# Two-layer graph network: adjacency, carry and attribute products of an edge group behind its V products, attribute sums in a PSUM bank of their own

## The chip, the cores and the metric

One Trainium2 chip, one of its cores. The metric is the device time of the whole program in microseconds, median over runs. TensorE (PE) multiplies and writes PSUM, the vector engine (DVE) and ScalarE (ACT) read PSUM, GpSimd (POOL) issues indirect gathers from DRAM, and SyncE (SP) issues the other transfers. Each engine works through its own queue in order; semaphores connect them.

## What is computed

Two graph layers over 6250 nodes with 128 features and 200000 edges `(src, dst)`, sorted by `dst`. The first layer is attention over the edges of each destination node, the second sums neighbours, with edge attributes of 128 columns in it.

```python
def _L0_gnn_ref(x, edge_index, W, att_src, att_dst, bias):      # called with h = relu(layernorm(x))
    xp = (x @ W).reshape(n, H, F)                                 # H = 4 heads, F = 32
    e = leaky_relu(a_s[src] + a_d[dst], 0.2)
    m = segment_max(e, dst);  e = exp(e - m[dst])
    denom = segment_sum(e, dst)
    msg = (e / denom[dst])[:, :, None] * xp[src]
    return relu(segment_sum(msg, dst).reshape(n, H * F) + bias)

def _L1_gnn_ref(x, edge_index, edge_attr, We, be, W1, b1, W2, b2):
    edge_agg = segment_sum(edge_attr @ We + be, dst)
    x_comb = concatenate([x, edge_agg], axis=-1)
    neigh = segment_sum(x_comb[src], dst)
    return relu((x_comb + neigh) @ W1 + b1) @ W2 + b2
```

## The kernel before

**Setup** (to about 135 us) writes a node table to DRAM (features times W, a logit per head and a one: 133 useful columns), and tables of destination logits and running peaks.

**The group loop** (87 groups, 136 to about 2410 us) is what the change touches. A group is 2304 edges: 128 partitions times J = 18 slots. Since edges are sorted, the destinations of a group lie in a window of 128 nodes. Groups are processed by a function `item(n, b, it)` on each engine, with buffers `b` alternating between two. For group n:

- GpSimd gathers table rows into `V[b]`, 18 indirect transfers (L816). `yield_to_chain` makes its slot 6 wait for `cback` of the group before, slot 8 for `mg`, slot 11 for `look`, and slots 14, 15 and 16 for the three parts of that group's V products.
- The vector engine copies the logits (L1638, behind the last gather), scans them for a running maximum by node (L1643), builds the one-hot window selection `selH` (L1477 with output `selb`) and continues the maximum over partition borders. For that, TensorE transposes `thru` (L1138), ScalarE copies it (`thruT`), TensorE transposes the tails of the scan (L1142), the vector engine scans those (L1651), and TensorE brings the result back (`cback`, L1144). This is the carry.
- `add_sums` (L1536) adds the sums of group n-1 to the state of its window, and the steps of `finish_...` and `newton_...` turn that state into the window's layer-1 input, interleaved with the chain of group n.
- The peaks go through the products `mg` (L1161) and `look` (lk, L1177) to become logits per edge (L1725 to L1737). ScalarE takes their exponential, the vector engine scales V in three parts (L1742).
- TensorE sums V over the edges of each node: the V products, 18 matmuls of 133 columns in fp32, each two instructions (L1194), in three parts, `sumV`. Between the second and third part lies `project_window(n - 1)` (L1113, L1114).
- The attribute sums `sumA` do the same with the 128 attribute columns, 18 matmuls, 36 instructions (L1133). They stand in the same PSUM bank as `sumV` (`pv[b]`, columns 133 to 260).
- The adjacency products (L1123 and L1125): a count matrix of source by destination for the second layer, 18 chunks per group. Product c goes to PSUM bank `pab[c % 3]` and has to wait until the copy of c-3 is out; `keep_adjacency` on ScalarE (L852 with output `xsb`) copies each at an offset read from `offs`. The marks from which they are made come from `edge_marks` on the vector engine (L1477 with output `tabb`), six slots at a time. L1125 of product c carries over slot c-1, with product 0 using slot 17 of the group before.

The order of the work is written out by hand in `item` of each engine. On TensorE before: carry of n, adjacency 15 to 17 of n-1, `mg`, adjacency 0 to 2, attribute sums 0 to 2, `look`, adjacency 3 to 5, attribute sums 3 to 17, window transposes of n-1, adjacency 6 to 8, V products, adjacency 9 to 14. ScalarE's copies stand in the matching places.

SyncE's `item` issues, in its order, the stores of the sums and the peaks, the index, peak and row loads, the attribute load of group n+2 (L453, waiting for `am_b`, the end of the attribute sums of n), the state load, and the stores of residual, projection and adjacency of n-1 (L526).

**The second layer** (from about 2436 us) multiplies the stored count matrix by the layer-1 input, 33 x 49 products of 384 columns (L1248). The change does not touch it.

## Time and profile before

| | |
|---|---|
| median of 3 runs | 2847.75 us (2842.62 to 2861.96) |
| the profiled execution | 2858.93 us, span 2857.1 us |
| TensorE matmul busy | 1976.5 us (69%), mean granted clock 0.792 |
| vector engine busy | 1783.3 us (62%) |
| GpSimd busy | 1680.0 us (59%) |
| ScalarE busy | 1074.5 us (38%) |
| DMA | 196 GB/s mean over the span |

No engine is busy all the time. The group loop is a ring of waits through all of them, so busy shares do not say what a move costs: one has to follow a turn of the ring. In the views below, a line is `start, duration, engine, source line, operation, output <- input, count [idle time before <- what ended it]`, in microseconds. PEld is the weight load of a TensorE instruction. A granted clock of 1.00 is 2.4 GHz and 0.50 is 1.2 GHz.

### The profile page before, as it was taken

The page shows a single profiled execution, that of the slowest core. Times are in us where ns is not written, and L with a number is a line of the kernel's source. Part 1 is how long each engine was busy: PE and PEld are TensorE (multiplying, and loading weights), DVE is VectorE, ACT ScalarE, POOL GpSimd, SP SyncE. Part 2 cuts the span into 40 slices and gives each one's busy share as a digit, 9 for nine tenths or more (in the row PEclk, how much of TensorE's full clock was granted, in tenths as well). Part 3 has the DMA queues.
Part 4 walks back from the last instruction along what each step waited for, and adds up shares of the span by engine and source line. Part 5 has one row for each costly group of instructions (what it writes and reads, how often), then busy time and mean ns, then how long its engine had stood idle before and what let it go on. Part 6 is the DMA issues. An engine that isn't in the chain of part 4 may idle for free.

```text
span 2857.1 us, 64216 instructions
## 1 busy us (share of the span) xinstructions
PE 1976.5 (69%) x16208; PEld 1633.0 (57%) x16208; DVE 1783.3 (62%) x6198; ACT 1074.5 (38%) x2295; POOL 1680.0 (59%) x1626
## 2 busy tenths in 40 slices
PE   3267667666766766676666667666766765899998
PEld 3155555555555554555555555555555554788887
DVE  6467667766766776677667767777776675311111
ACT  3044444444444444444444444444444443100000
POOL 4376777777777677777777777777777773000000
PEclk8677777777777777777777777777777777999999
DMA  9966666666666666666675666666666665666663
GB/s 177 132 189 182 192 210 210 176 198 211 186 189 209 202 187 195 211 197 186 205 209 176 198 210 201 182 205 211 195 180 211 211 182 186 233 221 219 212 223 135
DMA packets 276907, 560.29 MB, mean 196 GB/s; under 512 B 113395, under 2 KB 211139, under 8 KB 248081
## 3 DMA queue, kind: packets, MB, share of 16 engines
q1 hardware_dynamic: 226763, 444.37, 45.9%
q0 software_dynamic: 50112, 115.56, 19.7%
q8 instruction: 12, 0.20, 0.0%
q14 instruction: 20, 0.16, 0.0%
HBM read 382.53 MB, written 177.22 MB: 196 GB/s over the span
## 4 chain that ended last, share of the span: by engine, by line
PE 48%; issue 15%; DMA 14%; DVE 8%; POOL 5%; ACT 3%; SPq 3%; ACTq 1%; POOLq 1%; DVEq 1%
PE pv L1133 16%; DMA big<-table,idx 13%; PE pv L1248 9%; PE pv L1194 6%; POOL big L816 5%; PE pt L1248 4%; PE pt L1123 4%; ACT big L852 2%; PE pa L1123 2%; PE pa L1177 1%; ACT xsb L852 1%; PE pm L1142 1%; PE pm L1161 1%; ACTq L905 1%; DVE pre L1643 1%
## 5 line engine op out<-in xcount | busy, mean ns | idle before, releaser
L816 POOL DMA_INDIRECT big<-table,idx x1566 | 1646.8, 1052 | 679.2 <-issue 454.4
L852 ACT ACTIVATE xsb<-pt 128x343 f32 x1042 | 477.2, 458 | 971.5 <-PE pt L1125 685.3
L1133 PE MATMUL pv<-big 128*128 128x128 f32 x3132 | 487.2, 320 | 10.3 <-ACT big L852 10.2
L1133 PEld LDWEIGHTS pv<-big 128*128 128x128 f32 x3132 | 450.8, 229 | 48.8 <-issue 24.9
L1123 PE MATMUL pt<-tabb 128*128 128x343 bf16 x1042 | 392.6, 377 | 51.0 <-ACT xsb L852 51.0
L1194 PE MATMUL pv<-big 128*128 128x133 f32 x3132 | 390.7, 279 | 0.0
L1638 DVE COPY logit<-big 128x72 f32<-128x72 f32 x87 | 21.5, 248 | 574.6 <-DMA big<-table,idx 574.6
L1194 PEld LDWEIGHTS pv<-big 128*128 128x128 f32 x3132 | 367.9, 190 | 4.3
L1477 DVE TENSOR_TENSOR tabb<-iotah,keyp 128x2064 bf16<-128x2064 bf16 x261 | 321.9, 1233 | 0.0
L1142 PE MATMUL pm<-ident,pre 128*4 128x128 f32 x87 | 32.5, 374 | 394.4 <-DVE pre L1643 393.9
L1248 PE MATMUL pv<-big,xsb 128*128 128x384 bf16 (+1 forms) x1617 | 279.3, 330 | 18.6 <-DVE big L1779 18.6
L852 ACT ACTIVATE xsb<-pa 128x343 f32 x521 | 238.9, 458 | 90.3 <-ACT xsb L852 67.4
L1248 PEld LDWEIGHTS pv<-big,xsb 128*128 128x128 bf16 (+1 forms) x1617 | 230.4, 147 | 52.5 <-issue 21.5
L1742 DVE TENSOR_TENSOR big<-big,pm 128x768 f32<-128x768 f32 x261 | 233.5, 950 | 26.1 <-ACT pm L852 26.1
L1142 PEld LDWEIGHTS pm<-ident,pre 128*4 128x4 f32 x87 | 7.2, 82 | 411.9 <-DVE pre L1643 411.9
L1125 PE MATMUL pt<-tabb 128*128 128x49 bf16 x1041 | 221.9, 213 | 0.0
L1123 PE MATMUL pa<-tabb 128*128 128x343 bf16 x521 | 196.6, 377 | 24.8 <-ACT xsb L852 24.0
L1123 PEld LDWEIGHTS pt<-tabb 128*128 128x128 bf16 x1042 | 113.7, 109 | 134.6 <-ACT xsb L852 88.9
L852 ACT ACTIVATE big<-selb 128x2304 f32<-128x2304 bf16 x87 | 184.2, 2117 | 1.0 <-DVE selb L1477 1.0
L852 ACT ACTIVATE fhT<-pt,b1s 128x128 f32<-128x128 f32 (+1 forms) x49 | 18.0, 367 | 388.6 <-PE pt L1225 388.6
L1792 DVE TENSOR_TENSOR fy<-pa,fxw 128x128 f32<-128x128 f32 (+1 forms) x49 | 14.3, 292 | 227.1 <-PE pa L1232 227.1
L1161 PE MATMUL pm<-peaks,selb 128*128 128x13 bf16 x1566 | 56.4, 174 | 142.7 <-DVE peaks L1513 142.7
(289 smaller groups left out, 3016.1 us busy)
## 6 DMA issues: line engine op xcount, KB each, us to landing
adj<-xsb SPq DMA_DIRECT2D x87, 1568.0 KB, 6.5
big<-in_edge_attr_dram SPq DMA_DIRECT2D x87, 1152.0 KB
xsb<-adj SPq DMA_DIRECT2D x33, 1568.0 KB, 6.1
selb<-rel SPq DMA_DIRECT2D x87, 576.0 KB
tabb<-adj SPq DMA_DIRECT2D x16, 1568.0 KB, 6.1
big<-table,idx POOLq DMA_INDIRECT x1566
state<-sums SPq DMA_DIRECT2D x87, 130.5 KB
sums<-state SPq DMA_DIRECT2D x87, 130.5 KB, 2.3
```

The source lines that it names most:

```text
L816: pool.indirect_dma_start(out=V[b][:, j, 0:rows], out_offset=None, in_=table, in_offset=bass.IndirectOffsetOnAxis(ap=index[b][:, j:j + 1], ...
L852: return nc.scalar.activation(out_, in_, func, **kw).then_inc(s(name), 1)
L905: _, at = nc.values_load_multi_w_load_instructions(offs[0:1, bass.DynSlice(n * OW + lo, hi - lo)], engines=[mybir.EngineType.Activation], ...
L1123: ins = nc.tensor.matmul(pab[c % 3], ohl[:, c, :], ohk[:, c, 0:KW], start=True, stop=alone)
L1125: ins = nc.tensor.matmul(pab[c % 3][:, 0:NB], ohl[:, (c - 1) % J, :], ohc[:, (c - 1) % J, 0:NB], start=False, stop=True)
L1133: ins = nc.tensor.matmul(sumA[b], SEL[b][:, j, :], AT[b][:, j, :], start=(j == 0), stop=(j == J - 1))
L1142: nc.tensor.transpose(tailT, pre1[:, :, J - 1], ident[:, :]).then_inc(s("tailT_b"), 1)
L1161: ins = nc.tensor.matmul(mg, selH[:, j, :], peaks[:, j, :], start=(j == 0), stop=(j == J - 1))
L1194: ins = nc.tensor.matmul(sumV[b], SEL[b][:, j, :], V[b][:, j, 0:TAB], start=(j == 0), stop=(j == J - 1))
L1248: ins = nc.tensor.matmul(pay[k][0:rows, 0:NK * C], adjT[k][:, 0:rows, h], yb[:, h, :], start=(h == 0), stop=(h == NB - 1))
L1477: return v.tensor_tensor(to.rearrange("p j (w e) -> p j w e", e=2), v_in, at, ALU.is_equal)
L1742: v.tensor_tensor(v4, v4, wps[:, js, :].rearrange("p j (h a) -> p j h a", a=1) .to_broadcast([128, QUART, H, F]), ALU.mult).then_inc(s("vw ...
```

## The change

The adjacency and attribute work of a group moves behind the group's V products on TensorE: adjacency 0 to 8, all 18 attribute products, adjacency 9 to 17. ScalarE copies the 18 adjacency products in one piece at the end of its `item`. The attribute sums go to bank `pc`, a single buffer for both parities, and the vector engine adds them with an instruction of its own. The edge marks are made later by one step (0 in front of `look`, 1 and 2 at the end). SyncE issues the attribute load of n+2 at the end of its `item`.

```diff
--- before.py
+++ after.py
@@ -286,7 +286,7 @@
         mg = pm[:, 264:264 + NK * H + 1]
         lk = pa[0][:, 0:2 * NK * H * J].rearrange("p (j c) -> p j c", c=2 * NK * H)
         sumV = [pv[b][:, 0:TAB] for b in range(2)]
-        sumA = [pv[b][:, TAB:ST] for b in range(2)]
+        sumA = pc[:, 0:C]
         finT = pa[0][:, 0:2 * C]
         finY = pa[0][:, 256:256 + C]
         ptH = pt[0][:, :].bitcast(BF16)
@@ -561,8 +561,6 @@
                 if not last:
                     load_peak(n + 1, 1 - b, base_next)
                     load_rows(n + 1)
-                if ahead is not None:
-                    load_attributes(n + 2, b, ahead)
                 if before_first:
                     sp.wait_ge(s("tab_out"), 32 * (TAB_CHUNKS + 1))
                 load_sums(n, base)
@@ -572,6 +570,8 @@
                     store_projected(n - 2, base_of(n - 2))
                 if not before_first:
                     store_adjacency(n - 1, 1 - b)
+                if ahead is not None:
+                    load_attributes(n + 2, b, ahead)
 
             for b in range(2):
                 item(b, b, 0)
@@ -924,17 +924,12 @@
                 if not (isinstance(n, int) and n == 0):
                     act.wait_ge(s("tails_b"), n)
                 a(thruT[:, :], thruP, ACT.Copy, "thru_c")
-                if finish_before:
-                    keep_adjacency(n - 1, 1 - b, 15, 18)
                 after(act, s("sel_b"), n)
                 if not (isinstance(n, int) and n < 2):
                     act.wait_ge(s("vm_b"), n * QN - QN)
                 after(act, s("am_b"), n, 2)
                 a(SEL[b], selH, ACT.Copy, "selc_b")
-                if not is_extra:
-                    after_dma(act, s("adj_out"), n - 1)
-                    keep_adjacency(n, b, 0, 3)
-                else:
+                if is_extra:
                     after(act, s("look"), n, 1)
                     for r in range(3):
                         act.wait_ge(s("sttr"), n * 3 + (r + 1 - 3 * NG))
@@ -943,19 +938,17 @@
                 a(fold[b][:, :], fd[:, :], ACT.Exp, "fold_b")
                 if finish_before:
                     normalise_window(n - 1)
-                if not is_extra:
-                    keep_adjacency(n, b, 3, 6)
                 act.wait_ge(s("lks_b"), n * 5 + 5)
                 a(wps, lre[:, :, :], ACT.Exp, "wp_b")
                 a(V[b][:, :, C:C + H], lre[:, :, :], ACT.Exp, "w_b")
                 if finish_before:
                     evacuate_window(n - 1)
                 if not is_extra:
-                    keep_adjacency(n, b, 6, 15)
+                    after_dma(act, s("adj_out"), n - 1)
+                    keep_adjacency(n, b, 0, 18)
             act.wait_ge(s("offs_b"), 5)
             act.wait_ge(s("masks"), 11)
             groups(act, item)
-            keep_adjacency(NG - 1, 0, 15, 18)
             normalise_window(NG - 1)
             evacuate_window(NG - 1)
 
@@ -1130,7 +1123,7 @@
                 finish_before = not is_extra and not (isinstance(n, int) and n == 0)
                 def attribute_sums(lo, hi):
                     for j in range(lo, hi):
-                        ins = nc.tensor.matmul(sumA[b], SEL[b][:, j, :], AT[b][:, j, :],
+                        ins = nc.tensor.matmul(sumA, SEL[b][:, j, :], AT[b][:, j, :],
                                                start=(j == 0), stop=(j == J - 1))
                     return ins
 
@@ -1143,8 +1136,6 @@
                 after(pe, s("tails_b"), n)
                 nc.tensor.matmul(cback, tails[:, 0:128], ident[0:H, 0:H], start=True, stop=True)\
                     .then_inc(s("cback_b"), 1)
-                if finish_before:
-                    adjacency(n - 1, 15, 18)
 
                 after(pe, s("sel_b"), n)
                 if is_extra:
@@ -1160,13 +1151,6 @@
                 for j in range(J):
                     ins = nc.tensor.matmul(mg, selH[:, j, :], peaks[:, j, :], start=(j == 0), stop=(j == J - 1))
                 ins.then_inc(s("mg_b"), 1)
-                if not is_extra:
-                    adjacency(n, 0, 3)
-
-                after(pe, s("selc_b"), n)
-                pe.wait_ge(s(f"attr{b}"), it * 16 + 16)
-                after(pe, s("merged"), n, 2)
-                attribute_sums(0, 3)
 
                 pe.wait_ge(s("sh_b"), n * 5 + 5)
                 if is_extra:
@@ -1177,13 +1161,9 @@
                     ins = nc.tensor.matmul(lk[:, j, :], selT[:, j * 128:(j + 1) * 128], parts[b],
                                            start=True, stop=True)
                 ins.then_inc(s("look"), 1)
-                if not is_extra:
-                    adjacency(n, 3, 6)
-                attribute_sums(3, J).then_inc(s("am_b"), 1)
+
                 if finish_before:
                     transpose_window(n - 1)
-                if not is_extra:
-                    adjacency(n, 6, 9)
 
                 after(pe, s("w_b"), n)
                 for q in range(QN):
@@ -1195,9 +1175,14 @@
                                                start=(j == 0), stop=(j == J - 1))
                     ins.then_inc(s("vm_b"), 1)
                 if not is_extra:
-                    adjacency(n, 9, 15)
+                    adjacency(n, 0, 9)
+                after(pe, s("selc_b"), n)
+                pe.wait_ge(s(f"attr{b}"), it * 16 + 16)
+                after(pe, s("merged"), n, 1)
+                attribute_sums(0, J).then_inc(s("am_b"), 1)
+                if not is_extra:
+                    adjacency(n, 9, 18)
             groups(pe, item)
-            adjacency(NG - 1, 15, 18)
             transpose_window(NG - 1)
             project_window(NG - 1)
 
@@ -1532,8 +1517,11 @@
 
             def add_sums(n, b):
                 dve.wait_ge(s("vm_b"), n * QN + QN)
-                dve.wait_ge(s("ms_b"), n * 2 + 2)
-                v.tensor_tensor(state[:, :], state[:, :], pv[b][:, 0:ST], ALU.add).then_inc(s("merged"), 1)
+                dve.wait_ge(s("ms_b"), n * 3 + 2)
+                v.tensor_tensor(state[:, 0:TAB], state[:, 0:TAB], pv[b][:, 0:TAB], ALU.add).then_inc(s("ms_b"), 1)
+                after(dve, s("am_b"), n)
+                dve.wait_ge(s("ms_b"), n * 3 + 3)
+                v.tensor_tensor(state[:, TAB:ST], state[:, TAB:ST], sumA, ALU.add).then_inc(s("merged"), 1)
 
 
             def done(m, k):
@@ -1719,7 +1707,7 @@
                 between(newton_step, 2)
                 between(finish_shift)
                 if not is_extra:
-                    edge_marks(n, 1)
+                    edge_marks(n, 0)
 
                 after(dve, s("look"), n)
                 v.tensor_reduce(lks[:, :, :].rearrange("p j (g h) -> p (j g) h", h=H),
@@ -1742,9 +1730,8 @@
                     v.tensor_tensor(v4, v4, wps[:, js, :].rearrange("p j (h a) -> p j h a", a=1)
                                     .to_broadcast([128, QUART, H, F]), ALU.mult).then_inc(s("vw_b"), 1)
                 if not is_extra:
+                    edge_marks(n, 1)
                     edge_marks(n, 2)
-                    if not (isinstance(n, int) and n == NG - 1):
-                        edge_marks(n + 1, 0)
                 if is_extra:
                     rescale_state(n, b)
                     add_sums(n, b)
@@ -1752,7 +1739,6 @@
             dve.wait_ge(s("h_ready"), NQ)
             v.memset(xsb[:, 0:2 * ADW], 0.0).then_inc(s("masks"), 1)
             dve.wait_ge(s("masks"), 11)
-            edge_marks(0, 0)
             groups(dve, item)
 
             m = NG - 1
```

## Rows read from the trace of the kernel before

**Rows 1.** page, costliest groups: what, count, busy us, mean ns, idle us before, releaser

```profile
L816 POOL DMA_INDIRECT big<-table,idx x1566 | 1646.8, 1052 | 679.2 <-issue 454.4
...
L1638 DVE COPY logit<-big 128x72 f32<-128x72 f32 x87 | 21.5, 248 | 574.6 <-DMA big<-table,idx 574.6
...
L1142 PE MATMUL pm<-ident,pre 128*4 128x128 f32 x87 | 32.5, 374 | 394.4 <-DVE pre L1643 393.9
```

**Rows 2.** tile view of logit: ns min/median/max, first and last start us

```profile
L1638 DVE COPY logit<-big x87: 216/221/429, 136.7 to 2389.5; 128x72 f32<-128x72 f32 x87
```

**Rows 3.** timeline behind one group's V products: start us, duration us, what, idle before

```profile
1411.44 0.46 ACT L852 ACTIVATE xsb<-pt 128x343 f32 x1 [1.93 <-issue]
...
1412.69 1.53 PE L1194 MATMUL pv<-big 128*128 128x133 f32 x12
...
1414.05 0.31 PE L1123 MATMUL pt<-tabb 128*128 128x343 bf16 x1
...
1414.51 0.46 ACT L852 ACTIVATE xsb<-pt 128x343 f32 x1 [1.35 <-PE pt L1125]
...
1416.45 0.27 PE L1138 MATMUL pm<-ident,thru 128*4 128x128 f32 x1
...
1417.64 0.46 ACT L852 ACTIVATE xsb<-pt 128x343 f32 x1 [0.17 <-ACT xsb L852]
...
1417.99 0.25 ACT L852 ACTIVATE thruT<-pm 4x128 f32<-4x128 f32 x1
```

**Rows 4.** timeline, start of the next group's chain

```profile
1420.99 0.22 DVE L1638 COPY logit<-big 128x72 f32<-128x72 f32 x1 [6.46 <-DMA big<-table,idx]
...
1421.68 0.37 PE L1142 MATMUL pm<-ident,pre 128*4 128x128 f32 x1 [4.96 <-DVE pre L1643]
...
1422.79 0.28 DVE L1528 TENSOR_TENSOR state<-state,fold 128x128 f32<-128x128 f32 x1
...
1423.06 0.40 DVE L1651 TENSOR_TENSOR_SCAN tails<-thruT,pm 4x128 f32<-4x128 f32 x1
...
1423.39 0.39 DVE L1536 TENSOR_TENSOR state<-state,pv 128x261 f32<-128x261 f32 x1
```

**Rows 5.** timeline, the same group on to its V products

```profile
1426.84 0.65 PE L1161 MATMUL pm<-peaks,selb 128*128 128x13 bf16 x18 [1.63 <-DVE peaks L1513]
...
1432.07 0.60 DVE L1725 TENSOR_REDUCE lks<-pa 128x144 f32<-128x432 f32 x1
...
1434.01 2.68 DVE L1742 TENSOR_TENSOR big<-big,pm 128x768 f32<-128x768 f32 x3 [0.30 <-ACT pm L852]
...
1435.90 2.97 PE L1194 MATMUL pv<-big 128*128 128x133 f32 x24
...
1439.14 1.53 PE L1194 MATMUL pv<-big 128*128 128x133 f32 x12
```

**Rows 6.** timeline, mg product and attribute sums of the group before

```profile
1400.92 0.65 PE L1161 MATMUL pm<-peaks,selb 128*128 128x13 bf16 x18 [1.63 <-DVE peaks L1513]
...
1402.78 1.35 PEld L1133 LDWEIGHTS pv<-big 128*128 128x128 f32 x6 [0.59 <-issue]
...
1405.28 3.59 PE L1133 MATMUL pv<-big 128*128 128x128 f32 x30
```

**Rows 7.** windows: length, busy PE, PEld, DVE, ACT, POOL, then clock, DMA share, GB/s

```profile
1403.00:1404.00 1.00, 1.00 (x5) 1.00 (x6) 0.96 (x10) 0.74 (x2) 0.69 (x2) 0.50 0.61 67
...
1404.00:1405.00 1.00, 1.00 (x24) 0.88 (x23) 0.95 (x3) 0.65 (x3) 0.69 (x2) 0.59 0.25 15
...
1418.00:1419.00 1.00, 0.00 (x0) 0.00 (x0) 0.00 (x0) 0.24 (x2) 0.69 (x2) 0.73 0.85 306
...
1432.00:1433.00 1.00, 1.00 (x10) 1.00 (x10) 0.93 (x4) 0.78 (x2) 0.76 (x1) 0.94 0.75 227
```

**Rows 8.** timeline of SyncE's queue

```profile
1409.04 0.33 SPq L453 DMA_DIRECT2D big<-in_edge_attr_dram  x1
...
1413.69 0.33 SPq L526 DMA_DIRECT2D adj<-xsb  x1
```

## The prediction

> **What bounds the kernel now.** I read the page first: the costliest groups show the vector engine waiting 574.6 us before the copy L1638 for the last gather of a group, and TensorE waiting 394.4 us for the scan L1643 that follows it [rows 1]. The tile view of `logit` gives the rhythm: 87 groups, first and last copy at 136.7 and 2389.5 us, so 2252.8 / 86 = 26.2 us a group, and these 86 periods are 79% of the span [rows 2]. The rest (setup, and the second layer from about 2436 us) the change does not touch.
>
> GpSimd's gathers need 1646.8 + 454.4 us over 1566 instructions, 1.34 us each, 18 a group: 24.2 us [rows 1]. That is below 26.2, and GpSimd also waits for TensorE (slots 14 to 16 wait for the three parts of the V products of the group before). So what repeats is a loop through all engines, and I follow one turn of it in the timeline [rows 3 to 5]:
>
> - V products end at 1412.69 + 1.53 = 1414.22. Call that point T.
> - Behind T, TensorE does 6 adjacency products and the `thru` transpose, and is free after 1416.45 + 0.27, that is T+2.5; ScalarE has copied them and `thruT` by 1418.24, T+4.0 [rows 3].
> - The group's last gather lands and L1638 starts at 1420.99, T+6.8. TensorE has then been idle 4.96 us. The tails scan L1651 starts at 1423.06, **T+8.84** [rows 4].
> - From the scan to the end of the first third of the V scaling: 1434.01 + 2.68 / 3 = 1434.90: **11.84 us**. In this stretch the vector engine is never idle for long, it sets the pace (its `look` reduction starts at 1432.07 behind one set of edge marks) [rows 5].
> - From there to the end of the V products, 1439.14 + 1.53 = 1440.67: **5.77 us** [rows 5].
>
> Sum 26.45 us, near the mean of 26.2. The reader should see two things. The slack between T and L1638 is the only long idle time of TensorE. And the work that the change takes out of the 11.84 us (6 + 3 adjacency products, 18 attribute products) mostly lay there under the vector engine's chain, in time in which TensorE had nothing else to do.
>
> **The change part by part.** *Behind T* TensorE now has 18 adjacency products instead of 6 and all 36 attribute instructions (18 products, two instructions each) ahead of the next group's `thru` transpose; ScalarE has 18 copies ahead of its `thruT` copy. Both queues are in order, and the scan L1651 needs both. Step by step:
>
> 1. The first copy starts at T+0.3 as now (1414.51). Copies follow each other every (1417.64 − 1414.51) / 5 = 0.626 us, because each waits for the one before [rows 3]. There are three PSUM banks, so product c waits for copy c−3: product 8 starts when copy 5 ends, T + 0.3 + 5 × 0.626 + 0.46 = T+3.9. The attribute sums start at about T+4.1.
> 2. 36 attribute instructions at full clock: 3.59 / 30 = 0.12 us each [rows 6], 4.3 us, to T+8.4. ScalarE runs dry meanwhile (its 9 copies end at T+5.9).
> 3. Product 9 starts then; its copy follows 1414.51 − 1414.05 = 0.46 later [rows 3], T+8.8, and 9 copies end at T+8.8 + 9 × 0.626 = T+14.4.
> 4. Then 0.17 gap and 0.25 for `thruT`, 0.37 for the transpose L1142 [rows 3, 4], and the scan starts at **T+15.3**, 6.5 us later than now. The gather has long landed (T+6.8), and the vector engine has done its selection (L1477) in the wait, so the 2.07 us between L1638 and the scan vanish into it.
>
> Bounds of this term: no less than 18 × 0.626 + 0.3 + 0.8 = T+12.4 if the attribute sums hid completely behind copies (+3.6); no more than T+19.1 if they ran at half clock (0.225 each by the x6 row [rows 6], 3.8 us more). I take 15.3, since the order of the queue allows no overlap beyond three banks.
>
> *Between the scan and the scaled V.* The add of 261 columns (0.39 us, right behind the scan, ahead of the carry) becomes two; the 128-column operation L1528 takes 0.28 [rows 4], so 0.56 − 0.39, and a wait between: **+0.2** (0 to 0.3). One set of edge marks stays in front of `look`, now number 0. The work removed was TensorE's, behind the vector engine's chain: 0. What would be gained if it was not is at most the late start in the next term. The copy to `SEL` behind `thruT` still has 10 us before it is needed.
>
> *V products.* Today the attribute sums run right ahead of them, which does two things. It delays their start (1435.90 against 1434.90), and it brings the clock up: the granted clock is 0.50 in the slice 1403 to 1404 and rises within the next one (mean 0.59, so at about 1404.8), 3.9 us after TensorE became dense at 1400.9; in the next group it rises at the start of slice 1432 to 1433 (0.94), 5.2 us after 1426.8 [rows 5 to 7]. It falls back at 1418 to 1419, two us after TensorE went idle [rows 7]. So the level is 2.4 GHz for all V products today. Afterwards TensorE has only 18 small products twice and a few transposes between T+13 and the first scaled third, so I expect 1.2 GHz when V starts and a rise some 4.5 us (the mean of 3.9 and 5.2) into it. In 4.5 us 20 instructions at 0.225 pass, the other 16 at 2.97 / 24 = 0.124 take 2.0, and the window projection between them 0.5: **7.0 us** against 5.77, **+1.2**. Bounds: 4.8 at full clock throughout (−1.0, the late start of 1435.90 − 1434.90 gained), 36 × 0.225 + 0.7 = 8.8 if it rises only at the end (+3.0).
>
> *Queues.* SP: the attribute load of group n+2 moves behind the adjacency store and waits for `am_b` at T+8.4 (now issued at 1409.04, T−5.2). It is queued ahead of the next group's sum store, which itself waits for the add behind T+15.3, and of the peak store, later still: nothing waits for it, and the data has over a period. The adjacency store (now 1413.69) can go a little earlier [rows 8]. GpSimd: slot 6 waits for the carry product, now at T+16, slots 8 and 11 for mg and look; from T+16 on 8 gathers of 1.34 bring it to slot 14 near T+27, about when the V products start, and slots 16 and 17 follow T' with 7 us to spare before the next scan. Cost 0; without that cover each late us would count fully. ScalarE's 18 offset loads in one go (9 take 1.93 us today [rows 3]) lie beside the V products: 0. The marks for slots 12 to 17 wait for the first adjacency product (T+0.3) and end at T+2.5, when the vector engine only waits for the gather: 0.
>
> **Sum.** 6.5 + 0.2 + 1.2 = +7.9 us a group, a period of about 34.1. 86 × 7.9 = 679. The end of the last group grows by 8.5 (its window waits for the attribute sums at T+8.4) + 1.4: 10. The profiled execution took 2858.9 us, which gives 3548; the median of the runs is 11 us lower: 3537, so I predict **3540 us**.
>
> **Rivals.**
> - *The V products run at full clock* (chance 0.12). The dense stretch behind T is 13 us long, and if the level outlasts it or returns at once, the third term is −1.0 instead of +1.2: 86 × 2.2 = 189 less, about 3350 us. Against it: today's clock falls 2 us after TensorE goes idle. The Trainium skill, TensorE: Matmul & The Clock Gate, section on HAM oscillation, advises laying the products next to each other so that the engine stays warm; by that rule this change would be rewarded with this case. Today's trace shows full clock exactly where products stand dense ahead of V.
> - *The clock sinks in the copy-paced stretch* (0.12). With one product of 343 columns (0.31 us [rows 3]) and a small one every 0.626 us, TensorE is only part busy from T to T+4.1, a load that no row shows for long. The attribute sums then run at 0.225, +3.8 a group, 86 × 3.8 = 327 more, 3867 us, or about 3700 if it recovers halfway.
> - *The moved work is covered and the kernel gets faster* (0.03). The place is T to L1638. If TensorE and ScalarE were done by T+8.6, the collision of the last gathers with the attribute load gone and V starting 1.0 earlier, the loop would fall to GpSimd's own 24.2 us: 86 × 2.0 = 172 less, 2675 us. It decides at ScalarE's queue: 18 × 0.626 = 11.3 us is already over 8.6 before any attribute product.
> - *The gain in the chain just pays the tail* (0.03), within 1%: this would need 6 to 7 us back from the 11.84, of which TensorE's own work was a small part.
>
> **How the numbers follow.** Likeliest (0.70): 3540, with the V term between 6.7 and 8.8 and the tail give or take a us, 3430 to 3700. The range has to leave out no more than two in ten: 3400 to 3700 holds this case and the half-recovered part of the second rival. Faster by over 1%: 0.03; within 1% (about what a measurement of this kernel can tell from no change): 0.03; slower: 0.94.
>
> **What would show it.** L1638 no longer waits on the scan's path: the tails scan should start some 9 us behind L1638 instead of 2. The `thruT` copy should directly follow the 18th copy at T+14.4. Adjacency copies every 0.63 us in two blocks of nine with a gap of 3 us. V products in over 6.5 us with a clock of 0.50 at their start. GpSimd waiting long at slot 6 for L1144. I am wrong if the period is under 31 us, which would mean that the attribute sums or copies overlap, or if V starts at full clock.

## The result and the profile after

The changed kernel takes 3640.72 us (median of 10, 3639.48 to 3643.75) against 2855.07 us for the kernel before (10 runs, 2842.62 to 2867.03). The ratio is 1.2756, 95% interval 1.2732 to 1.2779: slower by 27.6%. The forecast was 3540, range 3400 to 3700. The profiled executions differ by 3643.25 − 2858.93 = 784 us.

The page of the changed kernel, engine totals first, then groups as line, engine, operation, output and inputs, count | busy us, mean ns | idle before, releaser:

```profile
PE 2246.4 (62%) x16208; PEld 1795.1 (49%) x16208; DVE 1820.2 (50%) x6285; ACT 1089.9 (30%) x2295; POOL 1668.9 (46%) x1626
...
L816 POOL DMA_INDIRECT big<-table,idx x1566 | 1635.6, 1044 | 1458.3 <-PE pm L1137 573.7
...
L1174 PE MATMUL pv<-big 128*128 128x133 f32 x3132 | 586.4, 364 | 135.5 <-DVE big L1730 135.5
...
L1126 PE MATMUL pc<-big 128*128 128x128 f32 x3132 | 449.7, 313 | 0.0
...
L1639 DVE TENSOR_TENSOR_SCAN tails<-thruT,pm 4x128 f32<-4x128 f32 x87 | 35.6, 409 | 782.0 <-PE pm L1135 782.0
```

The lines have moved: L1174 are the V products (before L1194), L1126 the attribute sums (before L1133), L1639 the tails scan (before L1651), L1135 the tail transpose (before L1142), L1626 the logit copy (before L1638). The long wait of the vector engine used to stand before the logit copy and end with a gather [rows 1]. The longest one now stands before the tails scan, 782.0 us, and ends with TensorE. GpSimd, which nothing held for long, now waits 573.7 us for the carry product L1137.

The tile view of `logit` gives the period, (3156.5 − 130.9) / 86 = 35.2 us against 26.2 [rows 2]. The stretch from the first copy to the last grows from 2252.8 to 3025.6 us; 773 of the 784 us are there:

```profile
L1626 DVE COPY logit<-big x87: 218/223/259, 130.9 to 3156.5; 128x72 f32<-128x72 f32 x87
```

One turn of the changed loop. L1730 scales V, L852 is the helper of ScalarE's copies, L1521 and L1524 are the two adds that replace the one of before. Timeline (start us, duration us, what, idle before):

```profile
1801.81 2.68 DVE L1730 TENSOR_TENSOR big<-big,pm 128x768 f32<-128x768 f32 x3 [0.30 <-ACT pm L852]
...
1802.82 5.69 PE L1174 MATMUL pv<-big 128*128 128x133 f32 x24 [1.60 <-DVE big L1730]
...
1808.84 1.53 PE L1174 MATMUL pv<-big 128*128 128x133 f32 x12
...
1810.67 0.46 ACT L852 ACTIVATE xsb<-pt 128x343 f32 x1 [8.44 <-PE pt L1118]
...
1814.56 4.26 PE L1126 MATMUL pc<-big 128*128 128x128 f32 x36
1815.08 0.22 DVE L1626 COPY logit<-big 128x72 f32<-128x72 f32 x1 [2.25 <-DMA big<-table,idx]
...
1815.77 0.46 ACT L852 ACTIVATE xsb<-pt 128x343 f32 x1 [0.18 <-ACT xsb L852]
...
1819.12 0.46 ACT L852 ACTIVATE xsb<-pt 128x343 f32 x1 [2.89 <-PE pt L1118]
...
1824.20 0.46 ACT L852 ACTIVATE xsb<-pt 128x343 f32 x1 [0.18 <-ACT xsb L852]
1824.67 0.27 ACT L852 ACTIVATE thruT<-pm 4x128 f32<-4x128 f32 x1
...
1825.56 0.41 DVE L1639 TENSOR_TENSOR_SCAN tails<-thruT,pm 4x128 f32<-4x128 f32 x1 [8.30 <-PE pm L1135]
1825.89 0.26 DVE L1521 TENSOR_TENSOR state<-state,pv 128x133 f32<-128x133 f32 x1
...
1826.25 0.29 DVE L1524 TENSOR_TENSOR state<-state,pc 128x128 f32<-128x128 f32 x1
```

TensorE's clock in the same V products, windows (length, busy PE, PEld, DVE, ACT, POOL with counts, then granted clock, DMA share, GB/s):

```profile
1803.00:1804.00 1.00, 1.00 (x5) 1.00 (x6) 1.00 (x2) 0.00 (x0) 0.69 (x2) 0.50 0.89 192
...
1808.00:1809.00 1.00, 1.00 (x9) 1.00 (x8) 0.00 (x0) 0.00 (x0) 0.00 (x0) 0.75 0.96 401
1809.00:1810.00 1.00, 1.00 (x12) 1.00 (x11) 0.00 (x0) 0.00 (x0) 0.70 (x1) 1.00 0.97 282
```

The V products end at T = 1810.37. Nine copies, a gap of 2.89 us while TensorE works through the attribute block (ScalarE waits), nine more copies, `thruT`, scan at T+15.19; the prediction said T+15.3 for a group of this kind. The gather had landed at T+4.7, and the vector engine idles 8.30 us before the scan. Compare [rows 3, 4].

From the starts and ends of the same instructions in all turns of the two profiled executions I took means of the three legs of the prediction. The logit copy L1626 starts when the last gather has landed.

| mean of 85 turns, us | before | changed | difference | forecast |
|---|---|---|---|---|
| T to tails scan | 8.64 | 16.03 | +7.39 | +6.5 |
| scan to first third scaled | 11.84 | 12.18 | +0.34 | +0.2 |
| first third scaled to end of V products | 5.76 | 7.09 | +1.33 | +1.2 |
| T to logit copy (inside the first leg) | 6.53 | 4.75 | | |

### The profile page after: what moved, and what is told of

The parts are those of the page before. It is cut to its first block, busy times and chain, and to the rows that moved or that the text cites. A ratio compares the mean times of both kernels' runs of the same rounds, so it can differ in the third digit from the quotient of the medians.

```text
span 3641.4 us, 63878 instructions
## 1 busy us (share of the span) xinstructions
PE 2246.4 (62%) x16208; PEld 1795.1 (49%) x16208; DVE 1820.2 (50%) x6285; ACT 1089.9 (30%) x2295; POOL 1668.9 (46%) x1626
## 4 chain that ended last, share of the span: by engine, by line
PE 43%; DVE 22%; ACT 17%; issue 11%; SPq 3%; ACTq 2%; DMA 1%; DVEq 1%
PE pv L1174 16%; ACT xsb L852 16%; PE pc L1126 12%; PE pv L1233 7%; DVE tabb L1462 4%; PE pt L1233 3%; DVE big L1730 2%; PE pt L1116 2%; ACTq L852 1%; DVE lks L1713 1%; DVE fy L1584 1%; PE pm L1135 1%; DVE fy L1604 1%; DVE fy L1593 1%; DVE node L1492 1%
## 5 line engine op out<-in xcount | busy, mean ns | idle before, releaser
L816 POOL DMA_INDIRECT big<-table,idx x1566 | 1635.6, 1044 | 1458.3 <-PE pm L1137 573.7
L852 ACT ACTIVATE xsb<-pt 128x343 f32 x1042 | 477.8, 459 | 1176.0 <-PE pt L1118 1017.3
L1174 PE MATMUL pv<-big 128*128 128x133 f32 x3132 | 586.4, 364 | 135.5 <-DVE big L1730 135.5
L1174 PEld LDWEIGHTS pv<-big 128*128 128x128 f32 x3132 | 559.0, 272 | 170.0 <-DVE big L1730 161.6
L1116 PE MATMUL pt<-tabb 128*128 128x343 bf16 x1042 | 340.7, 327 | 198.0 <-ACT xsb L852 194.3
L1126 PE MATMUL pc<-big 128*128 128x128 f32 x3132 | 449.7, 313 | 0.0
L1126 PEld LDWEIGHTS pc<-big 128*128 128x128 f32 x3132 | 436.6, 227 | 7.1
L1639 DVE TENSOR_TENSOR_SCAN tails<-thruT,pm 4x128 f32<-4x128 f32 x87 | 35.6, 409 | 782.0 <-PE pm L1135 782.0
L1462 DVE TENSOR_TENSOR tabb<-iotah,lop 128x768 bf16<-128x768 bf16 x261 | 145.3, 557 | 333.2 <-PE pt L1118 330.9
L852 ACT ACTIVATE xsb<-pa 128x343 f32 x521 | 238.8, 458 | 90.3 <-ACT xsb L852 90.3
L1730 DVE TENSOR_TENSOR big<-big,pm 128x768 f32<-128x768 f32 x261 | 233.5, 950 | 26.2 <-ACT pm L852 26.2
L1116 PE MATMUL pa<-tabb 128*128 128x343 bf16 x521 | 168.2, 323 | 99.4 <-ACT xsb L852 99.4
L1161 PE MATMUL pa<-node,selb 128*128 128x24 bf16 x1566 | 57.0, 182 | 209.7 <-DVE node L1498 209.7
L852 ACT ACTIVATE big<-selb 128x2304 f32<-128x2304 bf16 x87 | 183.9, 2114 | 1.0 <-DVE selb L1462 1.0
L1152 PEld LDWEIGHTS pm<-peaks,selb 128*128 128x128 bf16 x1566 | 48.4, 104 | 270.4 <-DVE peaks L1498 262.2
L852 ACT ACTIVATE fold<-fd 128x4 f32<-128x4 f32 x87 | 17.9, 206 | 499.9 <-DVE fd L1705 499.9
```

What stands on the lines that cost most here:

```text
L816: pool.indirect_dma_start(out=V[b][:, j, 0:rows], out_offset=None, in_=table, in_offset=bass.IndirectOffsetOnAxis(ap=index[b][:, j:j + 1], ...
L852: return nc.scalar.activation(out_, in_, func, **kw).then_inc(s(name), 1)
L1116: ins = nc.tensor.matmul(pab[c % 3], ohl[:, c, :], ohk[:, c, 0:KW], start=True, stop=alone)
L1126: ins = nc.tensor.matmul(sumA, SEL[b][:, j, :], AT[b][:, j, :], start=(j == 0), stop=(j == J - 1))
L1152: ins = nc.tensor.matmul(mg, selH[:, j, :], peaks[:, j, :], start=(j == 0), stop=(j == J - 1))
L1161: ins = nc.tensor.matmul(lk[:, j, :], selT[:, j * 128:(j + 1) * 128], parts[b], start=True, stop=True)
```

## The experiments

Each kernel below ran beside the kernel before on the same chip; the ratios are against that, and times of kernels that ran on different chips are compared by these ratios. In the code, `...` and brackets stand for what is left out. The legs are the means over all turns, as in the table above: *tail* (T to scan), *chain* (scan to first third scaled), *V* (to the end of the V products), and *landing* (T to logit copy).

### One part at a time: adjacency only

In the changed kernel the attribute sums go back ahead of the V products:

```diff
                 ins.then_inc(s("mg_b"), 1)
+                (waits for selc_b, attr, merged)
+                attribute_sums(0, 3)
 ...
                 ins.then_inc(s("look"), 1)
+                attribute_sums(3, J).then_inc(s("am_b"), 1)
 ...
-                    adjacency(n, 0, 9)
-                (waits) attribute_sums(0, J).then_inc(s("am_b"), 1)
-                    adjacency(n, 9, 18)
+                    adjacency(n, 0, 18)
```

> The changed kernel with the attribute sums back ahead of the V products (0 to 2 behind mg, 3 to 17 behind look); all 18 adjacency products stay behind V. My theory (the in-order tail behind V delays the carry): ScalarE's 18 copies run without a gap, 0.3 + 18 x 0.63 = 11.5 us behind the V products' end, so the tails scan starts near T+12.4 instead of T+16.0 (changed) and T+8.6 (before). Period +3.8 (tail) + 0.3 (second add), V term near before's 5.8: +4.1 x 86 = 353, about 3205 us. Rival (the move of the attribute sums is what costs, through the clock): about 2885 us.

Measured: 3244.82 us, ratio 1.1359 (1.1337 to 1.1380). Tail 12.33, chain 12.18, V 6.20, period 30.6. The scan is where the count of 18 copies puts it. The V leg was 0.4 longer than I had said: the stretch of the attribute sums lasted 9.05 us, against 6.73 before, 8.1 of it at the low clock against 3.4, and the V products started 1.51 us late instead of 0.99. That this comes from the adjacency products missing between them is my reading; no run takes it apart. Landing is 9.5 in this kernel, 3 us later than before, and costs nothing, because the tail is longer still.

### One part at a time: attributes only

On the kernel before, with bank, second add and load order of the change:

```diff
-                attribute_sums(0, 3)
 ...
-                attribute_sums(3, J).then_inc(s("am_b"), 1)
 ...
+                (waits for selc_b, attr, merged)
+                attribute_sums(0, J).then_inc(s("am_b"), 1)
                 if not is_extra:
                     adjacency(n, 9, 15)
```

> Kernel before with the attribute sums alone moved behind the V products, ahead of adjacency 9 to 14; own bank and second add as in the change, attribute load at the end of SyncE's item. My theory: 4.3 + 0.5 + 6 x 0.63 us behind T, scan near T+9.3 against T+8.6: +0.6; second add +0.3; V products with fewer dense products ahead of them start at half clock, +0.5 to +1.3. Sum +1.4 to +2.2 a group, 2975 to 3045 us. Rival (the attribute move is the main cost): above 3300 us. Rival (attribute sums ahead of V were the late start, so their move gains): 2800 us or less.

Measured: 2954.88 us, ratio 1.0341 (1.0322 to 1.0361), below the 2975 to 3045 that I expected. Tail 8.66, chain 12.25, V 6.40, landing 4.62, period 27.3. The 4.2 us of attribute sums and the six copies just fit in a tail as long as that of before. That is not the same as free: the later load of this kernel brings the landing forward by 1.9 us, and the kernel before needs 2.1 us from landing to scan, so a scan at about T+6.7 (an estimate) was open, and the attribute block used up what the load had gained.

The two parts cost 4.4 and 1.1 us a turn by themselves and 9.0 together. The missing 3.5 us (some 4, as both runs hold the second add, 0.5 us by itself below) are an interaction, and nearly all of it is in the tail: +3.7 and 0.0 us apart, +7.4 together. My reading, which the next run tests: the attribute block between two blocks of copies stops ScalarE, and the scan waits for both queues.

### Same work, interleaved

```diff
-                if not is_extra:
-                    adjacency(n, 0, 9)
                 (waits for selc_b, attr, merged)
-                attribute_sums(0, J).then_inc(s("am_b"), 1)
-                if not is_extra:
-                    adjacency(n, 9, 18)
+                for c in range(J):
+                    if not is_extra:
+                        adjacency(n, c, c + 1)
+                    ins = attribute_sums(c, c + 1)
+                ins.then_inc(s("am_b"), 1)
```

> The changed kernel, but behind the V products each adjacency product is followed by one attribute product (two instructions), so the attribute sums lie in the time in which TensorE waits for ScalarE's copies. Same work, other order. My theory (ScalarE runs dry for the attribute block, and that block sits on the path): 18 copies without a gap, scan at T+12.4 instead of T+16.0, V term as in the changed kernel (7.1): 31.7 us a period, 3340 us. Rival (TensorE's amount of work behind V is what costs, in whatever order): 3600 us or more.

Measured: 3293.92 us, ratio 1.1618 (1.1597 to 1.1639). Tail 12.21, chain 12.31, V 6.77, period 31.2. All work of the changed kernel stands behind V as before, and 3.8 us of its tail are gone. The timeline shows the copies without a gap up to `thruT`:

```profile
1405.58 0.46 ACT L852 ACTIVATE xsb<-pa 128x343 f32 x1 [0.17 <-ACT xsb L852]
1406.21 0.46 ACT L852 ACTIVATE xsb<-pt 128x343 f32 x1 [0.17 <-ACT xsb L852]
1406.56 0.25 ACT L852 ACTIVATE thruT<-pm 4x128 f32<-4x128 f32 x1
...
1407.33 0.41 DVE L1639 TENSOR_TENSOR_SCAN tails<-thruT,pm 4x128 f32<-4x128 f32 x1 [5.17 <-PE pm L1135]
```

The rival, that the amount of TensorE work behind V decides (3600 us or more), falls. The tail is also no longer than with the 18 copies alone (12.33), so the attribute products in the copies' gaps cost nothing there.

### The clock ahead of the V products

In the changed kernel, extra products into an unused part of bank `pc`, 4 behind `mg`, 4 behind `look`, 3 behind the window transposes:

```diff
+                for _ in range(4):
+                    nc.tensor.matmul(pc[:, 128:256], ident[:, :], iotaf[:, :], start=True, stop=True)
```

> The changed kernel with 11 extra fp32 products of 128 columns into an unused part of a bank (4 behind mg, 4 behind look, 3 behind the window transposes), in time in which TensorE only waits. Their results are used by nothing. My theory (the V products start at 1.2 GHz since TensorE is idle before them): V term from 7.1 to about 5.0, clock 1.00 at their start, -2.1 x 86 = -180: about 3460 us. Rival (the V term is long for another reason, such as the vector engine feeding it or DMA traffic): 3640 us or a little more.

Measured: 3394.93 us, ratio 1.1975 (1.1951 to 1.2000). V 5.21 (7.09), tail 15.08 (16.03), chain 12.16, period 32.4. 1914 added instructions make the kernel 2.8 us a turn faster. 1.9 of that is the V leg, which was expected, and 0.95 the tail, which was not: the attribute block behind V is faster too. I had expected the high clock at the start of V in every turn; it is there in 45 of 86, and in the other 41 it comes 1.5 to 1.8 us later. In the changed kernel it is there in none, before in all 86. Page rows of this kernel, to be held against L1174 and L1126 above:

```profile
L1180 PE MATMUL pv<-big 128*128 128x133 f32 x3132 | 422.9, 293 | 23.6 <-DVE big L1736 23.0
...
L1126 PE MATMUL pc<-big 128*128 128x128 f32 x3132 | 376.6, 280 | 0.0
```

V products 586.4 to 422.9 us, attribute sums 449.7 to 376.6. In the changed kernel the attribute block of 36 instructions lasts about 4.3 us in 31 of 85 turns and 5.5 to 5.9 in the other 54; with the fillers, 4.3 in 83 of 85. The timeline of the changed kernel above shows a short block (1814.56, 4.26 us). A long block, and the windows around it:

```profile
1425.84 5.88 PE L1126 MATMUL pc<-big 128*128 128x128 f32 x36
```

```profile
1425.00:1426.00 1.00, 0.72 (x5) 0.40 (x6) 0.00 (x0) 0.73 (x2) 0.92 (x1) 1.00 0.30 74
1426.00:1427.00 1.00, 1.00 (x7) 1.00 (x7) 0.43 (x2) 0.66 (x3) 0.69 (x2) 0.60 0.31 69
...
1428.00:1429.00 1.00, 1.00 (x6) 1.00 (x6) 0.63 (x3) 0.00 (x0) 1.00 (x1) 0.50 0.22 55
1429.00:1430.00 1.00, 1.00 (x9) 1.00 (x7) 0.00 (x0) 0.00 (x0) 0.69 (x2) 0.69 0.23 51
```

In the slices before, TensorE serves only copies (0.44 to 0.72 busy); in this turn the clock falls from 2.4 to 1.2 GHz just behind the start of the attribute block, and comes back within it. Over the 54 turns it falls between T+3.5 and T+4.8, and the block starts at about T+4.2. That is the second rival of the prediction, in its half-recovered form. But the copy-paced stretch does not decide alone: with the fillers it stands there unchanged, and the clock falls early in 3 of 86 turns. So the products ahead of V matter for the block behind it as well. What picks the turns in which the clock falls stays open.

### Bank and second add only

The kernel before with `sumA = pc[:, 0:C]`, and in `add_sums` the one add of 261 columns made two of 133 and 128; all work in its old place.

> Kernel before with only the bank of its own and the second add (133 + 128 columns instead of 261), all work in its old place. My theory: +0.34 us a group between the scan and the scaled V, as read from the two traces (11.84 to 12.18), 86 x 0.34 = 29: about 2884 us, ratio 1.010. Rival (the single buffered bank also makes TensorE wait for the add of the group before): more than 1 us a group, above 2940 us.

Measured: 2888.89 us, ratio 1.0099 (1.0078 to 1.0120). Chain 12.26. This is the second term of the sum by itself: +31 us, with an interval of 22 to 34, and +0.5 us a turn (period 26.7), of which the chain has 0.42.

### Load order only

The kernel before, SyncE alone:

```diff
-                if ahead is not None:
-                    load_attributes(n + 2, b, ahead)
 ...
                 if not before_first:
                     store_adjacency(n - 1, 1 - b)
+                if ahead is not None:
+                    load_attributes(n + 2, b, ahead)
```

> Kernel before with only SyncE's attribute load moved behind the adjacency store. My theory: the load now collides with the last gathers later or not at all; the gathers' landing, not the tail, ends the wait here, so between 0 and -0.5 us a group: 2812 to 2855 us. Rival (the later load makes the attribute sums wait): slower than 2880 us.

Measured: 3085.36 us, ratio 1.0801 (1.0784 to 1.0818). A clear miss: two lines of SyncE, not one engine instruction different, cost 8%. The time is in the rival's range, but not by the rival's way: the attribute products do not wait for the load (L1133 is idle for 10.4 us in the whole run, 10.3 before), the gathers do. Tail 11.22, landing 9.10 (6.53), chain and V as before. The timeline shows both large transfers issued half a microsecond apart ahead of the last two gathers, and the windows from 1421 to 1430 show the DMA engines 0.77 to 1.16 busy behind them:

```profile
1420.41 0.33 SPq L526 DMA_DIRECT2D adj<-xsb  x1
1420.93 0.35 SPq L453 DMA_DIRECT2D big<-in_edge_attr_dram  x1
...
1430.43 0.22 DVE L1638 COPY logit<-big 128x72 f32<-128x72 f32 x1 [9.74 <-DMA big<-table,idx]
```

```profile
1422.00:1423.00 1.00, 0.62 (x4) 0.23 (x4) 0.00 (x0) 0.66 (x3) 0.91 (x1) 1.00 1.02 401
...
1428.00:1429.00 1.00, 0.00 (x0) 0.00 (x0) 0.00 (x0) 0.00 (x0) 0.69 (x2) 0.50 0.97 410
...
1430.00:1431.00 1.00, 0.00 (x0) 0.00 (x0) 0.46 (x3) 0.00 (x0) 0.69 (x2) 0.50 0.28 74
```

At the 401 GB/s of these rows 1568 and 1152 KB take 7 us, an estimate. In the changed kernel the same order is harmless: there the load waits for the attribute sums behind V and is issued at T+8.5 to T+10.2, the last gather's instruction starts at T+2.0, and landing is 4.75. For how queued transfers share the engines, the Trainium skill (Trainium Kernel Development and Optimization, Key Constraints) says that transfers issued from the SyncE, ScalarE and GpSimd queues all run on the same 16 DMA engines and interleave; the delayed gathers (landing 9.10 against 6.53) agree with this.

### Orders that beat both kernels

The experiments gave three levers: attribute products in the gaps of the copy-paced tail are free, fewer of them ahead of V let V start on time, and the attribute load must not stand ahead of the last gathers. On the kernel before, with `k` = 12 or 9, bank `pc`, and the second add moved behind the second scan (`finish_weights` then waits for the first add only), attribute load at the end of SyncE's `item`:

```diff
-                attribute_sums(3, J).then_inc(s("am_b"), 1)
+                attribute_sums(3, k)
 ...
-                if not is_extra:
-                    adjacency(n, 9, 15)
+                at = k
+                for c in range(9, 15):
+                    if not is_extra:
+                        adjacency(n, c, c + 1)
+                    upto_ = k + (J - k) * (c - 8) // 6
+                    if upto_ > at:
+                        ins = attribute_sums(at, upto_)
+                        at = upto_
+                ins.then_inc(s("am_b"), 1)
```

> A new order on the kernel before: attribute products 12 to 17 move behind the V products, one after each of adjacency 9 to 14 while those wait for ScalarE; own bank, second add moved behind the second scan, attribute load at the end of SyncE's item. My theory (what is hidden in the copy-paced tail is free, and the last gathers land nearly 2 us earlier without the attribute load beside them, as they did with the attributes alone moved): scan at T+6.8 instead of T+8.6, V term -0.3, adds +0.1: -1.5 to -2.2 a group, 2670 to 2730 us. Rival (the clock: fewer dense products ahead of V let them start at 1.2 GHz, +0.7 to +1.3): 2730 to 2830 us.

> As the run before, with attribute products 9 to 17 behind V (one or two after each adjacency product). My theory: tail still within the copies; TensorE's work ahead of V shrinks further, so V starts on time, but more of it at 1.2 GHz: V term 5.3 to 6.2. 2670 to 2770 us; slower than the run before if the clock counts more than the late start.

Measured: k = 12, 2977.45 us, ratio 1.0506 (1.0484 to 1.0527), against expectation; k = 9, 2708.32 us, ratio 0.9548 (0.9530 to 0.9566). V is 4.90 and 4.85, and it starts at the high clock in 86 of 86 turns of either, so no clock was lost: neither of my theories had the reason for the difference. Landing is 8.58 and 5.71. Timelines of the two, k = 12 first:

```profile
1420.88 0.95 POOL L816 DMA_INDIRECT big<-table,idx  x1 [0.30 <-issue]
...
1421.22 0.35 SPq L453 DMA_DIRECT2D big<-in_edge_attr_dram  x1
...
1426.76 0.22 DVE L1650 COPY logit<-big 128x72 f32<-128x72 f32 x1 [7.84 <-DMA big<-table,idx]
```

```profile
1430.54 0.94 POOL L816 DMA_INDIRECT big<-table,idx  x1 [0.30 <-issue]
1431.54 0.35 SPq L453 DMA_DIRECT2D big<-in_edge_attr_dram  x1
...
1434.04 0.22 DVE L1650 COPY logit<-big 128x72 f32<-128x72 f32 x1 [5.47 <-DMA big<-table,idx]
```

With k = 12 the attribute sums end 0.67 us earlier, and the load is issued at 1421.22, inside the last gather's instruction (to 1421.83); with k = 9 it is issued at 1431.54, just behind it (1431.48). The logit copy follows the gather's instruction after 4.9 and 2.6 us. To separate load from order, the load goes behind the next group's sum store, near T+9, in both orders and in the kernel before:

```diff
                     store_sums(n - 1, base_before)
+                    if not last:
+                        load_attributes(n + 1, 1 - b, LAST if isinstance(n, int) and n + 1 == NG - 1 else (n + 1) * GE)
```

> The kernel before with one edit on SyncE: the attribute load is issued behind the next group's sum store, which waits for the add behind the tails scan (about T+9), so it never stands between the last gathers. My theory (the 6.5 us from T to the logit copy hold about 1.8 us of waiting behind the attribute load, as 4.6 to 4.7 us with the load behind the gathers shows): logit copy at T+4.8 to 5.5, the scan at T+7.0 to 7.6, -1.0 to -1.6 a group, 2700 to 2770 us. Rival (the adjacency store alone makes the gathers late, at the same cost): 2830 to 2860 us.

> The order with attribute products 12 to 17 behind V, with this later attribute load. If the load, issued at T+3.0 while the last gather's descriptors are written until T+3.6, was what made that order slow: logit copy from T+8.6 back to T+4.7 to 5.7, period 24.3 to 24.8 us, 2685 to 2730 us. If the number of attribute products ahead of V was the cause: unchanged, about 2975 us.

> The order with attribute products 9 to 17 behind V, with the later attribute load. The loop is at 24.6 us and GpSimd's own issue takes 24.2, so little is left: 24.2 to 24.6, 2670 to 2708 us, within 1.5% of the order with the earlier load (2708 on another set of runs).

Measured: 2765.60 us, ratio 0.9660 (0.9635 to 0.9686) for the kernel before; 2767.68, 0.9664 (0.9638 to 0.9690) for k = 12; 2767.90, 0.9663 (0.9636 to 0.9690) for k = 9. The order with k = 12 goes from 5% slower than before to 3.4% faster by this edit alone, so the load's place made it slow (it did not reach the 2685 to 2730 us that I had given it). And that edit by itself takes 3.4% off the kernel before (landing 6.53 to 5.47). My expectation for k = 9 missed too: the later load is worse there (landing 6.27 against 5.71). All three have a period of 25.1 us although their V legs are 5.79, 4.89 and 4.85. What sets 25.1 is open: the busy time of the gathers and the issue gaps between them, which gave 24.2 for the kernel before, give 23.6, 24.3 and 24.3 us a group here.

Last, k = 9 with the load at the end of the `item` and the adjacency store ahead of `store_projected`:

> The fastest order so far (attribute products 9 to 17 behind V, 0.955 of before), with SyncE's adjacency store ahead of the projection store, so that it is issued near T-3.5 instead of T-2.3. My theory (the 1568 KB store is the transfer that still stands ahead of the last gathers): logit copy 0.5 to 1.2 us earlier behind T (5.7 to about 4.9), period towards GpSimd's own 24.2, ratio to before 0.940 to 0.952. Rival (GpSimd's own rate is already the bound, so nothing more comes): ratio 0.953 to 0.957.

Measured: 2709.03 us, ratio 0.9467 (0.9452 to 0.9481). Landing 5.54 (5.71), period 24.4 (24.6). The ratio is in the range of my theory, the landing is not: 0.2 us earlier, where the theory needed 0.5 to 1.2. By ratio this is 0.8% better than k = 9 alone, by its own median it is equal (2709.03 and 2708.32, on different chips, beside which the kernel before took 2861.22 and 2836.77). Whether the earlier store brings anything stays open; the pair was not run on one chip. Either is about 5% faster than the kernel before and, by the ratios, about a quarter below the changed one.

## Why the prediction was right, and where its sizes were off

**What bounds.** The turn of the loop as cut in the prediction, T to scan, scan to first third, first third to T, held: the legs grow by 7.39 + 0.34 + 1.33 = 9.06 us. All three were forecast too small, by 1.2 us together, so no error hid another there.

**The tail, forecast +6.5, measured +7.39.** In turns with full clock the steps stand almost to the tenth: first copy T+0.3, attribute block T+4.2, its end T+8.4, scan T+15.19 (forecast 0.3, 4.1, 8.4, 15.3). What was mis-sized is step 2, the price of 0.12 us for each attribute instruction: in 54 of 85 turns part of the block ran at half clock (L1126 449.7 / 87 = 5.17 us a turn instead of 4.3). The scan stands at T+15.05 on the mean of the turns without this and at T+16.60 with it, so the clock costs 1.0 us of the mean of 16.03. I had this as a rival with all-or-half outcomes and a chance of 0.12; it belonged into the sum, as the half-recovered case. The whole leg missed by 0.9 us a turn, about 77 of the 100 us between forecast and result. The rest of the leg nearly cancels: the full-clock turns came out 0.25 under T+15.3, and the T+8.84 of before was one turn, where the mean is 8.64. The fillers remove the half clock together with the V loss (tail 15.08).

**The add, forecast +0.2, measured +0.34** in the trace and 31 us (1.0%) by itself. The bound of 0.3 was just too low. The second add starts 0.36 after the first, 1826.25 − 1825.89, not 0.28, and the two take 0.65 us where the one took 0.39 [rows 4]. That is 0.26 of the 0.34; the rest I did not follow.

**The V products, forecast +1.2, measured +1.33.** Half clock at their start in 86 of 86 turns, as forecast (0.50 in the slice from 1803 above), and back 4.6 us into them on the mean, 2.8 to 6.2 (forecast 4.5): 24 instructions in 5.69 us above, against 2.97 [rows 5]. They start 0.06 us behind the first scaled third instead of 1.0. The fillers show that it is the clock and not the feeding: 5.21.

The Trainium skill's advice that products laid next to each other stay warm (TensorE: Matmul & The Clock Gate, HAM oscillation) does not carry the first rival. The stretch behind V is longer now, but TensorE is 0.44 to 0.72 busy while it serves copies, and by the next V products the clock was low again in every turn. The fillers agree with the advice: with products in idle time ahead of V, its leg takes 5.21 us instead of 7.09.

**Queues, forecast 0.** GpSimd's waits at slot 6 are real (573.7 us) and off the path, as forecast. That the last gather lands 1.8 us earlier behind T than before (4.75 against 6.53) was not forecast; it costs and gains nothing under the longer tail, and only makes the distance from L1626 to the scan 11.3 us where I had given some 9. For SyncE the result, 0 in this change, was right for a narrower reason than I gave. I asked what waits for the load, and not what the load stands in front of. The load order alone costs 8.0%; in the change it is covered twice, by the wait for `am_b`, which puts the load behind the last gathers, and by a tail that is longer than any landing: adjacency only, where the load does stand ahead of the last gathers, has a landing of 9.5 under a tail of 12.33.

**The end of the last group, forecast +10.** From the last tails scan (2391.6 and 3166.9 us) to the end of the span it is 465.5 us before and 474.5 changed, +9.0. Against it stands something that the forecast did not have and that I did not follow: the first logit copy is 5.8 us earlier, 130.9 against 136.7.

**The rivals.** V at full clock: in no turn of the changed kernel, in 45 of 86 with fillers. Clock sinking in the copy-paced stretch: it came in its half-recovered form, and within the range. The chain pays the tail: no, the chain grew by 0.34 us. Covered and faster: refuted by the copies alone (adjacency only, tail 12.33 against the 8.6 from which it decides). Its grain of truth is the interleaved order, where nine attribute products in the copies' gaps and a load behind the gathers do give 5%.

## What to carry to other kernels

Work moved "behind" a block is free only up to the moment when the next item of the chain needs one of the same in-order queues; count both queues and ask which one starves the other, since alternating two kinds of work cost nothing in the tail here (12.21 us) where two blocks in a row cost both (16.03). A transfer is to be judged by what it stands in front of as much as by who waits for it: a large load issued 0.7 us earlier, ahead of the end of the last gather's instruction, cost 3 us a turn here. And the products that seem to delay a block can be the ones that give it its clock.

## What the runs showed that I had not expected

Adding 1914 TensorE instructions whose results nothing uses made the kernel about 6% faster (ratio to before 1.1975 instead of 1.2756, 2.8 us a turn). A load issued at T+3.0 instead of T+3.7 moved the landing of the last gather from T+5.7 to T+8.6. Behind the same copy-paced stretch the granted clock fell to 1.2 GHz in 54 turns and stayed at 2.4 GHz in 31, so two groups with the same instructions differ by 1.3 to 1.6 us.
